# Moving the softmax pieces of the slice feed-forwards of layers 0 and 1 to other steps

## The edit

In both stages the pieces of tiles 0, 1 and 2 of step m = i + 2 move to the end of step i, beside the projection and the return; the piece of tile 3 of step n = i + 1 stands at the start of step i. Norms are taken three steps ahead (p = i + 3). The two token sums of a step go to banks 0 and 1 in place of 2 and 0, with waits on the exponentials that read those banks; the turned weights start before the slice tokens are out. The prologue computes the first three pieces of step 1 as well. In layer 0 the wait on the finished tokens moves from the input streams to the gate's projection, which now stands behind the streams' output, and the product with the head weights goes to bank 6. The bias on VectorE is added earlier. The number of matmuls, activations and vector operations stays.

Lines that are taken out, hunks of ScalarE's loop in layer 0 (same order of pieces) and other details are left out.

```diff
--- before.py
+++ after.py
@@ -622,7 +622,9 @@
 
     nc, PS = core.nc, core.PS
     if n:
-        pe.wait_ge(s["st_ready"], n)
+        pe.wait_ge(s["xnT_ready"], n)
+    if n >= 2:
+        pe.wait_ge(s["st_ready"], n - 1)
     for t in range(G4):
         pe.wait_ge(s["xn_ready"], G4 * n + t + 1)
         last = nc.tensor.transpose(PS[:, 2, t * PT:(t + 1) * PT], core.xn_all[:, n % 2, t, :], core.ident[:, :])
@@ -686,8 +688,9 @@
 
     nc, PS = core.nc, core.PS
     pe.wait_ge(s["sw_ready"], G4 * n + NT * (b + 1))
+    pe.wait_ge(s["exp_done"], G4 * n + NT + b + 1)
     for j in range(NT):
-        last = nc.tensor.matmul(PS[:, 2 - 2 * b, :], core.xn_all[:, n % 2, NT * b + j, :], a.sw[:, NT * b + j, :],
+        last = nc.tensor.matmul(PS[:, b, :], core.xn_all[:, n % 2, NT * b + j, :], a.sw[:, NT * b + j, :],
                                 start=(j == 0), stop=(j == NT - 1))
     last.then_inc(s["tt_psum"], 1)
 
@@ -696,15 +699,17 @@
 
     nc, PS = core.nc, core.PS
     act.wait_ge(s["tt_psum"], PAIR * n + b + 1)
-    nc.scalar.activation(a.tt[:, b, :], PS[:, 2 - 2 * b, :], ACT.Copy).then_inc(s["tt_ready"], 1)
+    nc.scalar.activation(a.tt[:, b, :], PS[:, b, :], ACT.Copy).then_inc(s["tt_ready"], 1)
 
 
 def slice_tokens_tensor(core, pe, s, a, n):
 
     nc, PS = core.nc, core.PS
     half = H8 // 2
+    if n + 1 < STEPS:
+        pe.wait_ge(s["xnT_ready"], n + 2)
+    pe.wait_ge(s["tt_ready"], PAIR * (n + 1))
     for b in range(PAIR):
-        pe.wait_ge(s["tt_ready"], PAIR * n + b + 1)
         for h in range(H8):
             at = (h % half) * (C + 1)
             last = nc.tensor.matmul(PS[64 * b:64 * b + 64, 1 + h // half, at:at + C + 1], a.tt[:, b, h * G:(h + 1) * G],
@@ -733,6 +738,8 @@
 def turned_weights_tensor(core, pe, s, a, n, t):
 
     nc, PS = core.nc, core.PS
+    if t == 0:
+        pe.wait_ge(s["tt_ready"], PAIR * n + 1)
     if t == 1:
         pe.wait_ge(s["st_ready"], n + 1)
@@ -841,7 +848,7 @@
         load_block(core, [], [(wd[64 * o:64 * o + 64, n, 64 * o:64 * o + 64], w["L1_ffn_W_" + x])
                               for o in range(2) for n, x in enumerate("qkv")])
...
@@ -860,11 +867,11 @@
                 def heads(i):
                     pe.wait_ge(s["stT_ready"], i + 1)
...
                     for n in range(2):
                         nc.tensor.matmul(PS[:, 4 + n, :], wd[:, n, :], stT[:, :, :].rearrange("p k r -> p (k r)"),
                                          start=True, stop=True).then_inc(s["qk_psum"], 1)
+                    if i:
+                        pe.wait_ge(s["x_done"], i)
                     for k in range(KK):
                         last = nc.tensor.matmul(PS[:, 6, k * PT:(k + 1) * PT], stT[:, k, :], wd[:, 2, :],
                                                 start=True, stop=True)
@@ -898,50 +905,46 @@
                 slices_turn_tensor(core, pe, s, 0)
                 for t in range(G4):
                     logits_tensor(core, pe, s, a, 0, t)
+                slices_turn_tensor(core, pe, s, 1)
                 for b in range(PAIR):
                     token_sums_tensor(core, pe, s, a, 0, b)
                 slice_tokens_tensor(core, pe, s, a, 0)
                 for t in range(G4):
                     turned_weights_tensor(core, pe, s, a, 0, t)
...
+                for t in range(3):
+                    logits_tensor(core, pe, s, a, 1, t)
+                slices_turn_tensor(core, pe, s, 2)
                 for i in range(STEPS):
...
+                    n, m, p = i + 1, i + 2, i + 3
                     turned(i)
...
+                    if n < STEPS:
+                        logits_tensor(core, pe, s, a, n, 3)
                     heads(i)
...
+                    if n < STEPS:
+                        token_sums_tensor(core, pe, s, a, n, 0)
                     scores(i)
...
+                    if n < STEPS:
+                        token_sums_tensor(core, pe, s, a, n, 1)
+                        turned_weights_tensor(core, pe, s, a, n, 0)
+                        slice_tokens_tensor(core, pe, s, a, n)
                     turned_attention(i, 0)
                     turned_attention(i, 1)
...
+                    if n < STEPS:
+                        for t in range(1, G4):
+                            turned_weights_tensor(core, pe, s, a, n, t)
                     attended(i)
...
+                    if p < STEPS:
+                        slices_turn_tensor(core, pe, s, p)
+                    if m < STEPS:
+                        logits_tensor(core, pe, s, a, m, 0)
+                        logits_tensor(core, pe, s, a, m, 1)
                     projected_tensor(core, pe, s, a, i, osT, P_BANKS)
...
+                    if m < STEPS:
+                        logits_tensor(core, pe, s, a, m, 2)
                     returned_tensor(core, pe, s, a, i, OUT_BANK)
...
             @block.scalar
             def _(act):
...
                 def attention(i, odd):
@@ -953,42 +956,52 @@
...
+                    nc.scalar.activation(qkT[:, 0, :, :].rearrange("p k r -> p (k r)"), PS[:, 4, :], ACT.Copy, scale=SCALE)\
+                        .then_inc(s["qk_ready"], 1)
+                    if n < STEPS:
+                        exponentials_scalar(core, act, s, a, n, 3)
+                    act.wait_ge(s["v_psum"], i + 1)
+                    nc.scalar.activation(v[:, :], PS[:, 6, :], ACT.Copy)\
+                        .then_inc(s["v_ready"], 1)
+                    if n < STEPS:
+                        token_sums_scalar(core, act, s, a, n, 0)
                     attention(i, 0)
+                    if n < STEPS:
+                        token_sums_scalar(core, act, s, a, n, 1)
                     attention(i, 1)
...
+                    if n < STEPS:
+                        turned_weights_scalar(core, act, s, a, n, 0)
                     act.wait_ge(s["attnT_psum"], 2 * i + 1)
                     nc.scalar.activation(atT[:, 0, :, :].rearrange("p k r -> p (k r)"), PS[:, 4, :], ACT.Copy)\
                         .then_inc(s["attnT_ready"], 1)
...
+                    if n < STEPS:
+                        for t in range(1, G4):
+                            turned_weights_scalar(core, act, s, a, n, t)
                     act.wait_ge(s["os_psum"], i + 1)
                     nc.scalar.activation(osT[:, :, :].rearrange("p k r -> p (k r)"), PS[:, 6, :], ACT.Copy)\
                         .then_inc(s["os_ready"], 1)
+                    if p < STEPS:
+                        slices_turn_scalar(core, act, s, p)
+                    if m < STEPS:
+                        exponentials_scalar(core, act, s, a, m, 0)
                     projected_copy(core, act, nc.scalar.copy, s, a, i, 0, P_BANKS)
...
+                    if m < STEPS:
+                        exponentials_scalar(core, act, s, a, m, 1)
+                        exponentials_scalar(core, act, s, a, m, 2)
             @block.vector
@@ -1018,45 +1031,49 @@
                 slices_norm_vector(core, dve, s, 0)
                 slices_scale_vector(core, dve, s, 0)
                 slices_norm_vector(core, dve, s, 1)
+                slices_scale_vector(core, dve, s, 1)
+                slices_norm_vector(core, dve, s, 2)
                 for t in range(G4):
                     largest_vector(core, dve, s, a, 0, t)
                     normalise_vector(core, dve, s, a, 0, t)
                 slice_tokens_vector(core, dve, s, a, 0)
...
+                for t in range(3):
+                    largest_vector(core, dve, s, a, 1, t)
+                    normalise_vector(core, dve, s, a, 1, t)
+                slices_scale_vector(core, dve, s, 2)
                 for i in range(STEPS):
...
+                    n, m, p = i + 1, i + 2, i + 3
+                    if n < STEPS:
+                        largest_vector(core, dve, s, a, n, 3)
                     dve.wait_ge(s["qk_psum"], 2 * (i + 1))
                     nc.vector.tensor_copy(qkT[:, 1, :, :].rearrange("p k r -> p (k r)"), PS[:, 5, :])\
                         .then_inc(s["qk_ready"], 1)
...
+                    if p < STEPS:
+                        slices_norm_vector(core, dve, s, p)
+                    if n < STEPS:
+                        normalise_vector(core, dve, s, a, n, 3)
                     masked(i)
...
+                    biased_vector(core, dve, s, a, i)
                     attention(i, 0)
                     attention(i, 1)
...
+                    if n < STEPS:
+                        slice_tokens_vector(core, dve, s, a, n)
                     dve.wait_ge(s["attnT_psum"], 2 * (i + 1))
                     nc.vector.tensor_copy(atT[:, 1, :, :].rearrange("p k r -> p (k r)"), PS[:, 5, :])\
                         .then_inc(s["attnT_ready"], 1)
...
+                    if p < STEPS:
+                        slices_scale_vector(core, dve, s, p)
+                    if m < STEPS:
+                        largest_vector(core, dve, s, a, m, 0)
+                        largest_vector(core, dve, s, a, m, 1)
```

(142 more changed lines are left out.)

154 lines of the change are left out of this document (10 added, 144 removed).

## The program it belongs to

```python
def _L1_ffn_ref(x, ...):
    fx_mid = (x @ W_fx + b_fx).reshape(B, N, H, D).transpose(0, 2, 1, 3)
    x_mid = (x @ W_x + b_x).reshape(B, N, H, D).transpose(0, 2, 1, 3)
    temp = jnp.clip(temperature, 0.1, 5.0)
    slice_weights = jax.nn.softmax((x_mid @ W_slice + b_slice) / temp, axis=-1)
    slice_norm = slice_weights.sum(axis=2)
    slice_token = jnp.einsum('bhnc,bhng->bhgc', fx_mid, slice_weights)
    slice_token = slice_token / (slice_norm[..., None] + 1e-05)
    q = slice_token @ W_q
    k = slice_token @ W_k
    v = slice_token @ W_v
    attn = jax.nn.softmax(jnp.einsum('bhgc,bhkc->bhgk', q, k) * SCALE, axis=-1)
    out_slice = jnp.einsum('bhgk,bhkc->bhgc', attn, v)
    out_x = jnp.einsum('bhgc,bhng->bhnc', out_slice, slice_weights)
    out_x = out_x.transpose(0, 2, 1, 3).reshape(B, N, INNER)
    return out_x @ W_out + b_out
```

## Baseline

| | before |
|---|---|
| median of 3 runs | 6085.54 us (6083.45 to 6091.96) |
| profiled execution | 6066.38 us, span 6064.7 us |
| TensorE matmul busy | 4369.1 us, 72% of the span |
| VectorE busy | 3898.8 us, 64% |
| ScalarE busy | 1855.4 us, 31% |
| granted TensorE clock, mean | 0.869 of full |

### Its profile

How to read it: one execution, slowest core, us unless ns; L and a number is a source line. 1 busy time by engine, 2 the same in 40 slices (tenths; PEclk the granted TensorE clock), 3 DMA queues, 4 the chain that set the end, 5 groups by cost and what they waited for, 6 DMA issues and landing times. The chain is left out here.

```text
span 6064.7 us, 86065 instructions
## 1 busy us (share of the span) xinstructions
PE 4369.1 (72%) x25938; PEld 3308.7 (55%) x25938; DVE 3898.8 (64%) x18572; ACT 1855.4 (31%) x4781; POOL 725.8 (12%) x955
## 2 busy tenths in 40 slices
PE   6968888877677779988888888888881010466675
PEld 5746566555454568776666666656561010344564
DVE  7945655543556544548888788878788999444223
ACT  4623333322444434542222223233230000022232
POOL 1000000001000000001111011000001000037232
PEclk9968899889899889989999999989995565798898
DMA  1010000000000010000000000000000000001456
GB/s 33 1 32 1 1 1 1 1 3 8 1 1 1 1 44 1 1 1 1 2 1 1 2 1 1 1 1 1 1 1 0 0 1 0 1 20 50 132 167 190
DMA packets 84825, 107.55 MB, mean 18 GB/s; under 512 B 13064, under 2 KB 64912, under 8 KB 84368
## 3 DMA queue, kind: packets, MB, share of 16 engines
q1 hardware_dynamic: 75152, 82.89, 4.7%
q0 software_dynamic: 9216, 19.19, 0.9%
HBM read 78.68 MB, written 23.37 MB: 17 GB/s over the span
## 5 line engine op out<-in xcount | busy, mean ns | idle before, releaser
L2045 PE MATMUL PS<-xnT,l2f_w 128*128 128x512 f32 x1024 | 559.5, 673 | 0.0
L2050 PE MATMUL PS<-l2f_w,l2f_hT 128*128 128x128 f32 x4096 | 537.0, 287 | 7.0 <-DVE l2f_acc L2201 7.0
L2119 ACT ACTIVATE l2f_hT<-PS,l2f_b 128x512 f32<-128x512 f32 x512 | 351.3, 686 | 570.6 <-PE PS L2045 550.2
L2050 PEld LDWEIGHTS PS<-l2f_w,l2f_hT 128*128 128x128 f32 x4096 | 497.7, 199 | 7.4 <-issue 7.4
L3000 POOL TENSOR_TENSOR hh_scalars<-hh_scalars,hh_half 128x1 f32<-128x1 f32 x256 | 170.3, 665 | 1456.9 <-DVE hh_scalars L3011 1456.9
L1753 PE MATMUL PS<-l2g_hT,l2g_wih 128*128 128x128 f32 (+3 forms) x1152 | 304.6, 416 | 11.7 <-DVE l2g_hT L1889 11.7
L2045 PEld LDWEIGHTS PS<-xnT,l2f_w 128*128 128x128 f32 x1024 | 192.0, 209 | 140.1 <-issue 140.1
L1753 PEld LDWEIGHTS PS<-l2g_hT,l2g_wih 128*128 128x128 f32 x1152 | 220.0, 198 | 62.4 <-DVE l2g_hT L1889 19.8
L1809 ACT ACTIVATE l2g_gates<-PS,l2g_bias 128x128 f32<-128x128 f32 (+3 forms) x576 | 202.0, 423 | 157.6 <-PE PS L1759 120.3
L2974 PEld LDWEIGHTS PS<-ident,hh_v 128*128 128x128 f32 x768 | 114.9, 202 | 216.7 <-DVE hh_v L3027 202.6
L2974 PE MATMUL PS<-ident,hh_v 128*128 128x128 f32 x768 | 152.0, 310 | 96.6 <-DVE hh_v L3027 95.6
(11 more groups left out here) (690 smaller groups left out, 10998.6 us busy)
## 6 DMA issues: line engine op xcount, KB each, us to landing
l3f_pk<-L_ffn_pack_dram SPq DMA_DIRECT2D x71, 580.0 KB, 3.9
l3f_xs<-routed_rows SPq DMA_DIRECT2D x71, 132.0 KB, 2.2
l3f_yb<-routed_y SPq DMA_DIRECT2D x32, 256.0 KB, 4.4
l2f_w<-L_ffn_W_dram SPq DMA_DIRECT2D x16, 256.0 KB
out_dram<-x_resident SPq DMA_DIRECT2D x16, 256.0 KB, 4.4
l0f_inw<-L_ffn_hy_in_w_T_dram SPq DMA_DIRECT2D x1, 2336.0 KB, 8.4
routed_y<-l3f_y,l3f_slot POOLq DMA_INDIRECT x142, 3.7
routed_rows<-l3f_rows,l3f_at POOLq DMA_INDIRECT x128, 2.3
```

Source lines behind the costliest of these rows:

```text
L2045: nc.tensor.matmul(PS[:, 2 + k, :], w1[:, e, k * PT:(k + 1) * PT], core.xnT[:, :], start=True, stop=True).then_inc(s["h_psum"], 1)
L2050: last = nc.tensor.matmul(PS[:, e_bank(e), t * PT:(t + 1) * PT], hT[:, e % 2, k, t * PT:(t + 1) * PT], w2[:, e, k, :], start=(k == 0), sto ...
L2119: nc.scalar.activation(hT[:, e % 2, k, :], PS[:, 2 + k, :], ACT.Gelu, bias=b1[:, e, k:k + 1]).then_inc(s["gelu_done"], 1)
```

## Timing with the edit

Change in run time: -3.6%.

The changed kernel takes 5873.71 us, median of 4 runs (5860.82 to 5884.38), against 6088.75 us before, also 4 runs (6083.45 to 6100.45): 215 us less, ratio 0.9643, 95% interval 0.9619 to 0.9668. The profiled execution took 5884.38 us (span 5882.7), the longest of its four, while the one before took 6066.38 us (span 6064.7), less than any of its four; so the two traces show only 182 us of the 215.

The account below looks back on a forecast made before the run. TensorE, busiest and issuing in order, was taken to idle mostly on softmax computed in the step needing it. From 6085.5 us, less 75 per layer, plus 15 for prologues: 5950 us, 8 in 10 between 5870 and 6030.

Parts of the forecast that it names:

- The sum: Over both slice stages and prologues: 6085.5 - 75 - 75 + 15 = 5950 us.
- Layer 1, forecast 75 us: Layer 1's token sums wait 7.8 us a step for normalised weights; about 5 us goes, over 15 steps: 75 us.
- 2.8 (42 us in all) were given back: Layer 1, VectorE: fourth normalisation and its maxima before the masking return about 2.8 of 7.8 us a step.
- Layer 0, forecast 75 us: Layer 0's token sums and logits: nearly the whole wait for exponentials goes, 5 us x 15 = 75 us.
- pieces ahead of copies: Moved exponentials and maxima stand before the projection's copies; part of the 2 us a step loss case, slower 0.07.
- The prologues, forecast 15 us for both: Two prologues do three pieces with nothing beside them, about 3 x 2.6 us of ScalarE each, 15 us in all.
- The strongest rival: Both stages: moved pieces and bank-read waits lose net 2 us a step over 31 steps, 6147 us; slower 0.07.

## Review

### Why the prediction was right, and where its terms were off

The gain is the softmax wait of TensorE: in the kernel before, the token sums of layer 1 waited 116.3 us over 15 steps for weights computed in the same step; after the change they wait for none of them, and layer 1's 15 steps take 393.7 us in place of 536.4. With the pieces put back into the step and everything else left as changed, the kernel took 6121.57 us, 0.6% more than before the change, and the token sums of layer 1 waited 174.7 us again, 53.1 for the normalised weights and 121.6 for exponentials whose bank they now overwrite. That the change removes no work and wins by order alone was right. The size was not: the gain is 215 us where 135 was forecast, and 5874 us lies only 4 us inside the range of 5870 to 6030, which is luck. The sum had the waits and left out that the matmuls behind them get faster: in the traces TensorE's busy time in the two stages fell by 86 us and its idle time by 146 us.

- **Layer 1, forecast 75 us, measured 143.** Two errors. First, of the 7.8 us a step that the token sums waited, 2.8 (42 us in all) were given back for a fourth normalisation and its maxima on VectorE ahead of the attention's masking. The order before already had one normalisation and two maxima there, and the masking waited for them: the scores were done at 1855.41 us, the masking (L1000) started at 1856.53, right behind the normalisation, and over the 15 steps VectorE was never idle ahead of it:

```profile
1854.25 1.16 PE L878 MATMUL PS<-l1f_qkT 64*128 64x128 f32 x16
...
1855.92 0.69 DVE L681 TENSOR_TENSOR l1f_sw<-l1f_sw,l1f_rsum 128x512 f32<-128x512 f32 x1
1856.53 1.28 DVE L1000 TENSOR_TENSOR l1f_attn<-PS,l1f_same 128x512 f32<-128x512 f32 x2
```

  The timeline of one step after, first VectorE, then the scores on TensorE that the masking (L1013) needs (start, us, instruction, idle before it):

```profile
start us, us, engine line op out<-in xcount [idle before <-releaser]
...
1705.58 0.69 DVE L683 TENSOR_TENSOR l1f_sw<-l1f_sw,l1f_rsum 128x512 f32<-128x512 f32 x1
1706.70 1.29 DVE L1013 TENSOR_TENSOR l1f_attn<-PS,l1f_same 128x512 f32<-128x512 f32 x2 [0.43 <-PE PS L885]
```

```profile
1705.49 1.16 PE L885 MATMUL PS<-l1f_qkT 64*128 64x128 f32 x16
```

  The normalisation of tile 3 ends at 1706.27 us, the scores only at 1706.65, and the masking starts at 1706.70: it stood in a gap and cost nothing. Over the 15 steps VectorE stood idle 6.5 us ahead of the masking, until the scores came, 0.43 us a step. A piece ahead of a chain is to be priced against the time at which the chain's own operand comes. Second, the clock was left out of the sum: with the waits filled by idle matmuls and nothing else changed, layer 1 went from 536.4 to 516.5 us and its clock from 0.93 to 1.00, 20 us, and with the change TensorE's busy time there fell by 36 us. The profile before had shown it: the token sums took 859 ns a matmul, where those of the same shape in the projection of the slice tokens (L866) took 592.
- **Layer 0, forecast 75 us, measured 89, for partly other reasons.** The token sums' and logits' waits for the softmax went as forecast, from 78 us to none. But TensorE's idle time fell by only 39 us, since other products now wait; the other 50 us are shorter busy time, which the sum had at nothing. That 75 comes near 89 is luck in part. And 35 us come from a part that the sum had not: the gate's projection behind the streams' output. That part alone on the kernel before took layer 0 from 855.3 to 820.4 us, with 46 us less busy and 11 us more idle time, and the kernel to 0.9908 of its time. That leaves 54 us to the pieces. The stage before was 870 and 873 us in the two other executions that left it as it was, so 35 and 89 are the low end.
- **What layer 0 gave back.** The prediction named pieces ahead of copies as the way to a loss, with a guess of 2 us a step and no row behind it. It exists, ahead of another copy than the one named: ScalarE's exponentials of tile 1 held a copy that TensorE's next product needs, 35.0 us over 15 steps, and sent that product through at 398 ns a matmul, where it took 278 before the change. With the copy ahead of them the stage fell by another 48 us, to 718.6, and the kernel to 5833.65 us.
- **The prologues, forecast 15 us for both, measured 22 and 19 us of later start.** The two prologues themselves grew by 19 us each, as 3 of the 22 lie ahead of the stage. The forecast took ScalarE's 2.6 us a piece, but the pieces do not overlap there: VectorE takes the maxima of a tile only when the tile before is normalised. The timeline of VectorE in layer 0's prologue shows 4.1 us a tile, 12.2 us for three (438.07 to 450.28); what makes up the other 7 us was not taken apart:

```profile
438.07 0.69 DVE L658 TENSOR_REDUCE l0f_mx<-PS 128x8 f32<-128x512 f32 x1 [3.17 <-PE PS L650]
...
441.53 0.69 DVE L683 TENSOR_TENSOR l0f_sw<-l0f_sw,l0f_rsum 128x512 f32<-128x512 f32 x1
442.14 0.68 DVE L658 TENSOR_REDUCE l0f_mx<-PS 128x8 f32<-128x512 f32 x1
...
446.21 0.68 DVE L658 TENSOR_REDUCE l0f_mx<-PS 128x8 f32<-128x512 f32 x1
...
449.67 0.69 DVE L683 TENSOR_TENSOR l0f_sw<-l0f_sw,l0f_rsum 128x512 f32<-128x512 f32 x1
```

- **The strongest rival, a loss from the new waits and banks,** was real in the old order only. It was forecast as a loss of 2 us a step. With the pieces put back and the banks as changed, layer 1 took 611.9 us, 5 us a step more than the 536.4 before; with earlier norms and bias and the later wait alone, in the old banks, 581.1. So these parts cost 45 us there, the banks with their waits another 31, and on that ground the pieces' move is worth 218 us. In the new order TensorE waits for none of the normalisations that these parts delay.

The Trainium skill, page "Perfetto Trace Analysis", section "Matmul Optimizations", says that the matmul engine scales its power with utilization, so matmuls should run back-to-back in batches. The trace agrees: the same token sums took 859 ns a matmul behind idle waits and 605 behind filled ones.

Open: how the 123 us that layer 1 gained beyond what filling the waits gave divide between the wait itself and the other order of slice tokens and turned weights was not tried apart.

### What to carry to other kernels

When an engine that issues in order waits for a chain through two others (here maxima, exponentials, normalisation), move that chain a step ahead rather than a few instructions, and count the clock that the idle time had cost beside the wait. Price each moved piece against the time when the operand behind it is ready, and look for copies that the waiting engine needs: here exponentials ahead of one such copy cost 48 us. Test side parts (banks, earlier norms) in the order they are made for; in the old order they cost 45 us in layer 1, while in the new one TensorE showed no wait for what they delay.

### What the runs showed of the hardware

The state block's product on TensorE in the changed kernel, a step of layer 0 in the timeline:

```profile
845.95 0.66 PE L1292 MATMUL PS<-ident,l0f_yv 128*128 128x128 f32 x4 [0.74 <-DVE l0f_yv L1520]
849.10 6.62 PE L1300 MATMUL PS<-l0f_ygT,l0f_how 128*128 128x128 f32 x32 [2.49 <-ACT l0f_ygT L1416]
```

The same with ScalarE's copy ahead of the exponentials:

```profile
823.15 3.84 PE L1300 MATMUL PS<-l0f_ygT,l0f_how 128*128 128x128 f32 x32 [0.84 <-ACT l0f_ygT L1414]
```

Both kernels wait 0.74 us ahead of the transposes before it (L1292). After a further wait of 2.49 us its 32 recorded matmuls took 6.62 us, at a granted clock of 0.56 (849.10 to 855.72 us); after one of 0.84 us they took 3.84 us, at 1.00 (823.15 to 826.99 us). So idle time is paid twice here, once as the wait and once in the matmuls behind it. A piece's exponentials on ScalarE in the changed kernel:

```profile
844.68 1.75 ACT L667 ACTIVATE l0f_sw<-PS,l0f_mx 128x64 f32<-128x64 f32 x8 [0.54 <-DVE l0f_mx L658]
```

Eight of them, about 0.33 us each by the mean of their rows, take 1.75 us back to back, not 2.6: records of one engine overlap, and a sum of means overstates a run of small instructions.

A product with 512 columns in f32 leaves two records of 592 ns and takes 0.89 us: five of them filled 4.46 us.
